# An adaLN block on one Trainium2 core: the modulation weights in three loads, and a new order of masks, transposes and gate rows at the start

## The chip, the cores and the metric

The kernel runs on one core of a Trainium2 chip. A core has five engines that run their own instruction streams and meet through semaphores: TensorE (PE, matmuls; its weight loads are shown as PEld), VectorE (DVE), ScalarE (ACT), GpSimd (POOL) and SyncE (SP), which here issues nearly all transfers between the chip's memory and the core's. The metric is the time of one execution on the device in microseconds (us); the median of three runs of the kernel before is 355.87 us.

## The reference

Two samples of 2048 tokens with 256 features go through one transformer block whose normalisations are modulated by a condition vector.

```
mod = (silu(c) @ wmod).reshape(2, 6, 1, 256)        # wmod: 256 x 1536
sa, ca, ga, sb, cb, gb = the six parts of mod
ga, gb = sign(.) * max(|.|, 0.25)                   # the two gates
h = layernorm(x) * (1 + ca) + sa
x = x + ga * linear_attention(h, W_qkv, W_out)      # 16 heads, rope, elu(.)+1 features
h = layernorm(x) * (1 + cb) + sb
x = x + gb * ffn(h)                                 # per sample one of 8 experts, 256-1024-256, relu
```

The linear attention of a head forms `kv = sum over tokens of k_feat * v` and `k_sum`, and divides `q_feat @ kv` by `q_feat . k_sum`.

## The kernel before

The order of work is written out by hand, one stream for each engine; semaphores (`s_...`) hold it together. A sample has four chunks of 512 tokens (`NC = 4`), and each chunk four tiles of 128 tokens (`TPC = 4`). For each chunk DVE takes the statistics of x (`norm_stats`, lines 724 and 728), POOL makes the reciprocal deviation of them (`norm`, lines 364 to 372), and x is normalised into `xhat`: chunk 0 of sample 0 on DVE (line 736), all later chunks on ACT (`normalise_first`, line 528). PE transposes `xhat` into the PSUM tile `psT` (`turn`, line 1048: eight transposes against the identity `ident`). ACT evacuates it with shift and scale (`modulate`, line 540) to `hfull`, and for all chunks but the first to a rounded copy `hhi`; POOL forms the rest `hlo` (line 385). PE multiplies with the weights of keys into `psK` and of queries into `psQ`. For the first chunk this is one product in plain fp32 (`k_product`, line 1092; `q_product`, line 1121), for later chunks three products of split operands (line 1016). DVE and POOL do the rotary embedding (`k_products` 770/771, `q_products` 748/749, `k_rope` 406/407, `q_rope` 390/391), ACT takes exp and relu (570/571, 564/565), DVE joins them to the features, and PE sums key features times `xhat` into `psG` (`kth`, line 1138).

The change lies in the first 30 us, where the modulation is made of `wmod`, which stands in the tile `rawcat` in six blocks of 256 columns. Blocks 0 and 1 (shift and scale of the attention) are loaded first (semaphore `CMODA`), blocks 2 to 5 (first gate, shift and scale of the ffn, second gate) in one later load (`CMODB`). PE uses them so:

- `mod_columns(0)` (line 1028): blocks 0 and 1 as columns, for `modulate`; eight products with two output columns each.
- `spread_masks` (line 1172): four small products of the head mask `mh` with `ident`, into `psK`; ACT copies them to the tile `spread` (line 586). `spread` is needed much later (line 1164).
- `gate_rows(0)` and `gate_rows(1)` (line 1070): blocks 2 and 5 as rows, into `psG[:, 1]`; DVE makes the gates of both (`gate_parts` 804/806, `gates` 812).
- `shift_scale_rows` (line 1060): blocks 0 and 1 as rows, into `psG[:, 0]`; ACT copies them to `rowmod` (`mod_row`, line 593).
- `mod_columns(1)`: blocks 3 and 4 as columns, at the third chunk.

In the profile each fp32 matmul shows as two instructions, so `gate_rows(0)` is four rows of the trace, `k_product(0,0)` sixteen.

SP issues the loads in the order of its stream; all of them go to one queue (q1 of the page). ACT issues the first chunk of x and the key and query weights `wqk` on another. Before the first product PE runs three matmuls on zeros (`warm_up`, line 1055).

Of the kernel before, what the change touches and what calls it, by code (L numbers as in the profile page):

```python
# [28 lines left out]
ACT = mybir.ActivationFunctionType  # L29
AX = mybir.AxisListType  # L30

P = 128
HP = P // 2
B, T, D = 2, 2048, 256
HEADS, HD = 16, 16
HALF = HD // 2
TILE = 32
# [4 lines left out]
NC = T // CH  # L42
# [10 lines left out]
EARLY = [(b, 0) for b in range(1, B)]  # L53
TURN2 = (4, 6, 8, 10)
LAG2 = 4
NCONST = 15
S_KEYS = (0, 1, 0, 1)
K_PARTS = [[slice(0, TPC)]] * (NC - 1) + [[slice(0, TPC // 2), slice(TPC // 2, TPC)]]
KP = sum(map(len, K_PARTS))
# [4 lines left out]
def build(nc, x, wqk, wv, wout, wr, br, w1, b1t, w2, b2, c_t, wmod, eye, ropeq, ropek, mask_kv, mask_h, out):  # L64
    with ExitStack() as ctx:
# [9 lines left out]
        ident = sb("ident", [P, P])  # L75
# [183 lines left out]
        def rows(ap):  # L259
            return ap.rearrange("(k p) n -> p k n", p=P)  # L260
# [27 lines left out]
        def tiles(c):  # L288
            return slice(TPC * c, TPC * (c + 1))
# [1 line left out]
        def toks(c):  # L291
            return slice(CH * c, CH * (c + 1))

        (CQK, CEYE, CCT, CMODA, CMODB, CRQ0, CRQ1, CRQ2, CRQ3, CRK, CWV, CWO, CMK, CMH, CWR) = range(NCONST)


        @block.sync
        def _(sp):
            def load(sb_ap, dram_ap, which):
                sp.dma_start(sb_ap, dram_ap).then_inc(s_const[which], 16)  # L300


            load(ct[:], c_t, CCT)
            load(wmod_sb[:, :, 0:2 * D], rows(wmod)[:, :, 0:2 * D], CMODA)
            load(ident[:], eye, CEYE)
            sp.wait_ge(s_ini, 1)
            load(mh[:, 0:HEADS], mask_h, CMH)
            sp.dma_start(xres[:, 0, tiles(1), :], xv[0, :, tiles(1), :]).then_inc(s_x[1], 16)
            load(wmod_sb[:, :, 2 * D:], rows(wmod)[:, :, 2 * D:], CMODB)
            load(rk[:], ropek, CRK)  # L310
            load(rq[:, 0, :, :], ropeq[:, 0, :, :], CRQ0)
            sp.dma_start(xres[:, 0, tiles(2), :], xv[0, :, tiles(2), :]).then_inc(s_x[2], 16)
            load(wout_sb[:], rows(wout), CWO)
            load(rq[:, 1, :, :], ropeq[:, 1, :, :], CRQ1)
            sp.dma_start(xres[:, 0, tiles(3), :], xv[0, :, tiles(3), :]).then_inc(s_x[3], 16)
            load(rq[:, 2, :, :], ropeq[:, 2, :, :], CRQ2)
            load(rq[:, 3, :, :], ropeq[:, 3, :, :], CRQ3)
            load(wv_sb[:], rows(wv), CWV)
            load(mkv[:], mask_kv, CMK)
            load(wr_sb[:], rows(wr), CWR)  # L320
            load(br_sb[:], br.rearrange("(a e) -> a e", a=1), CWR)
            for c in range(NC):

                sp.wait_ge(s_mv[0], c + 1)
                sp.dma_start(xres[:, 1, tiles(c), :], xv[1, :, tiles(c), :]).then_inc(s_x[c], 16)
            for b in range(B):
                sp.wait_ge(s_idx, b + 1)
                if b == 0:
                    sp.wait_ge(s_rows, 1)
                    sp.wait_ge(s_grows, 2)  # L330
                else:
                    sp.wait_ge(s_w2, b * NF)
                    sp.wait_ge(s_w1, b * NF)
                    sp.wait_ge(s_gb2, b)
                e = sp.value_load(topi[0:1, 0:1], min_val=0, max_val=E - 1)
                sp.dma_start(w1raw, w1[e].rearrange("(k p) n -> p k n", p=P)).then_inc(s_wl[0], 16)
                sp.dma_start(b1c[:, b, :], b1t[e]).then_inc(s_wl[1], 16)
                sp.dma_start(w2raw, w2[e].rearrange("(f p) n -> p f n", p=P)).then_inc(s_wl[2], 16)
                if b == 0:
                    sp.wait_ge(s_km, B * KP)  # L340
                sp.dma_start(b2row[:], b2[e].partition_broadcast(P)).then_inc(s_wl[3], 16)
            stores = [(c // NC, tiles(c % NC)) for c in range(B * NC - 1)]
            stores += [(B - 1, slice(t, t + TPC // 2)) for t in (NT - TPC, NT - TPC // 2)]
            for i, (b, t) in enumerate(stores):
                sp.wait_ge(s_out, i + 1)
                sp.dma_start(ov[b, :, t, :], xres[:, b, t, :]).then_inc(s_st, 16)
            sp.wait_ge(s_st, 16 * len(stores))
# [158 lines left out]
        def _(act_e):  # L506
# [73 lines left out]
            def spread_masks():  # L580

                act_e.wait_ge(s_mask, 1)
                act_e.wait_ge(s_pini, 4 + NC)
                for r in range(TPC):
                    rows = slice(r * TILE, (r + 1) * TILE)
                    last = act_e.activation(spread[rows, r, :], psK[rows, 0, 0:P], ACT.Copy)
                last.then_inc(s_mask, 1)

            def mod_row(b):
# [22 lines left out]
            def relu(t):  # L612
# [4 lines left out]
                if t >= 2:  # L617
                    act_e.wait_ge(s_a, t - 1)
                act_e.activation(act[t % 2][:], psT[:, t % 2, :], ACT.Relu,  # L619
                                 bias=b1c[:, b, f:f + 1]).then_inc(s_act, 1)  # L620

            spread_masks()
            modulate(0, 0, 0)
            normalise_first(0, 1)
            for b in range(B):

# [78 lines left out]
        def _(dve):  # L705
# [193 lines left out]
            dve.tensor_copy(wqk_hi[:], wqk_raw).then_inc(s_wqk_hi, 1)  # L899
            norm_stats(0, 0, 1)  # L900
            norm_stats(0, 0, 2)
            gate_parts()
            gates(0)
            dve.wait_ge(s_ini, 2)
            for b in range(B):

                for c in range(NC):
                    if c == NC - 1 and b >= 1:
                        route_index(b - 1)
                    if (b, c) not in EARLY:  # L910
                        k_products(b, c)
                    if c == NC - 1 and b == 0:
                        norm_stats(0, b + 1, 1)
                        mod_columns(1)
# [95 lines left out]
        def _(pe):  # L1010
# [45 lines left out]

            def shift_scale_rows():

                for k in range(KD):
                    mm = pe.matmul(psG[:, 0, :], sTb[:, k, :], wmod_sb[:, k, 0:2 * D], start=(k == 0),  # L1060
                                   stop=(k == KD - 1))
                mm.then_inc(s_rows, 1)

            def gate_rows(g):

                pe.wait_ge(s_sTb, B)
                pe.wait_ge(s_const[CMODB], 16)
                src = (2, 5)[g]
                for k in range(KD):
                    mm = pe.matmul(psG[:, 1, g * D:(g + 1) * D], sTb[:, k, :],  # L1070
                                   wmod_sb[:, k, src * D:(src + 1) * D], start=(k == 0), stop=(k == KD - 1))
                mm.then_inc(s_grows, 1)
# [11 lines left out]
            def k_product(b, c):  # L1084
                j = S_KEYS[c]
                if (b, c) == (0, 0):
                    pe.wait_ge(s_mask, 2)
                    pe.wait_ge(s_hT[0], 1)
                    pe.wait_ge(s_const[CQK], 16)
                    for r in range(TPC):  # L1090
# [76 lines left out]
            def spread_masks():  # L1167

                pe.wait_ge(s_const[CMH], 16)
                pe.wait_ge(s_const[CEYE], 16)  # L1170
                for r in range(TPC):
                    mm = pe.matmul(psK[r * TILE:(r + 1) * TILE, 0, 0:P], mh[:], ident[:], start=True, stop=True)
                mm.then_inc(s_mask, 1)

            def out_product(b, c):
# [50 lines left out]
            warm_up(3)  # L1226
            pe.wait_ge(s_silu, 3)
            mod_columns(0)
            spread_masks()
            turn(0, 0, 0)  # L1230
            gate_rows(0)
            for b in range(B):

                for c in range(NC):
# [2 lines left out]
                        mod_columns(1)  # L1237
                    if (b, c) not in EARLY:
                        k_product(b, c)
                        if (b, c) == (0, 0):  # L1240
                            gate_rows(1)
                        if c + 1 < NC:
                            turn(0, b, c + 1)
                    if c == NC - 1 and b >= 1:
                        route_scores(b - 1)
                    q_product(b, c)
# [121 lines left out]
```

## Time and profile before

| | |
|---|---|
| median of three runs | 355.87 us (355.86 to 355.99) |
| the profiled execution | 356.51 us, its span 354.7 us |
| PE busy | 334.5 us, 94% of the span |
| DVE, POOL, ACT busy | 248.1, 175.0, 161.0 us |
| chain that ended last, by engine | PE 57%, DVE 14%, ACT 10%, POOL 7%, issue 7%, DMA 2% |
| transfers | 18.31 MB, of which most of the inputs in the first 26 us, at 300 to 420 GB/s |

The profile is one execution with every instruction's start and duration. Its span is 1.8 us shorter than the time of that execution, which is 0.64 us longer than the median. PE is busy nearly always, but the first 40 us are a sequence of waits between the engines, and a later stage of the kernel starts only when they are through. A wait is charged to the semaphore event that came last. The clock column (PEclk) is the rate granted to TensorE as a share of 2.4 GHz: 1.00 is 2.4 GHz, 0.50 is 1.2 GHz.

### The profile page before, as it was taken

How to read it: one execution, taken by the hardware profiler on the slowest of the kernel's cores; microseconds unless marked ns; L12 is line 12 of the kernel's file. 1: busy time of each engine (PE TensorE's matmuls, PEld its weight loads, DVE VectorE, ACT ScalarE, POOL GpSimd, SP SyncE). 2: the span in 40 equal slices, each digit the busy share in tenths (PEclk: the TensorE clock that was granted, in tenths of full speed). 3: DMA queues.
4: the chain of work that ended last, by engine and by line, in shares of the span. 5: the costliest groups of instructions: out<-in, count | busy, mean ns of one | idle time of the engine just before them, and what ended most of it. 6: DMA issues, size and time to landing. Idle time of an engine off the chain costs nothing.

```text
span 354.7 us, 5538 instructions
## 1 busy us (share of the span) xinstructions
PE 334.5 (94%) x2110; PEld 289.6 (82%) x2110; DVE 248.1 (70%) x410; ACT 161.0 (45%) x280; POOL 175.0 (49%) x180
## 2 busy tenths in 40 slices
PE   8899996999989888989999999999999999999996
PEld 4659795777877776678989899999999999999996
DVE  4576799759576677967899973747978796474442
ACT  1559654573668984145288422233432222222220
POOL 2447888279779575297999500004990740000000
PEclk9699999999999999999999999999999999999999
DMA  8990100000000007000000026100101001010011
GB/s 263 384 342 5 58 2 0 0 2 1 2 1 2 0 2 252 0 3 0 2 0 3 0 91 222 61 0 0 63 0 61 0 3 59 2 59 2 0 59 61
DMA packets 14620, 18.31 MB, mean 52 GB/s; under 512 B 1538, under 2 KB 12674, under 8 KB 14594
## 3 DMA queue, kind: packets, MB, share of 16 engines
q1 hardware_dynamic: 13794, 16.90, 14.2%
q10 hardware_dynamic: 800, 1.05, 0.9%
q8 instruction: 17, 0.28, 0.3%
q14 instruction: 9, 0.07, 0.1%
HBM read 13.76 MB, written 4.19 MB: 51 GB/s over the span
## 4 chain that ended last, share of the span: by engine, by line
PE 57%; DVE 14%; ACT 10%; POOL 7%; issue 7%; DMA 2%; SPq 1%; DVEq 0%; ACTq 0%; POOLq 0%
PE psT L1016 21%; PE psQ L1016 13%; PE psK L1016 11%; PE psQ L1184 3%; DMA rawcat<-wmod 2%; PE psG L1138 2%; PE psG L1184 2%; ACT hhi L540 2%; DVE a L868 2%; ACT hfull L540 2%; DVE stats L724 2%; PE psK L1092 1%; POOL hlo L385 1%; ACT uk L570 1%; POOL qs L400 1%
## 5 line engine op out<-in xcount | busy, mean ns | idle before, releaser
L619 ACT ACTIVATE act<-psT,b1c 128x512 f32<-128x512 f32 x64 | 43.9, 687 | 112.1 <-PE psT L1016 81.5
L868 DVE CAST a_late<-act 128x512 fp32r<-128x512 f32 x32 | 17.1, 535 | 31.9 <-ACT act L619 31.9
L412 POOL TENSOR_TENSOR w1split<-rawcat,w1split 128x256 fp32r<-128x256 f32 x16 | 15.0, 943 | 46.7 <-ACT w1split L603 46.7
L1016 PE MATMUL psT<-h2hi_even,w1split 128*128 128x512 f32 x128 | 35.7, 401 | 1.5 <-DVE h2lo_even L856 1.5
L1016 PE MATMUL psT<-h2hi_odd,w1split 128*128 128x512 f32 x128 | 35.2, 397 | 0.0
L868 DVE CAST a<-act 128x512 fp32r<-128x512 f32 x32 | 22.6, 705 | 18.0 <-ACT act L619 17.9
L1138 PE MATMUL psG<-xhat,kf 128*128 128x257 f32 x128 | 29.6, 383 | 4.4 <-DVE kf L778 3.4
L870 DVE TENSOR_TENSOR a<-act,a 128x512 fp32r<-128x512 f32 x32 | 32.5, 1016 | 1.1
L1138 PEld LDWEIGHTS psG<-xhat,kf 128*128 128x128 f32 x128 | 23.8, 189 | 9.8 <-DVE kf L778 5.2
L870 DVE TENSOR_TENSOR a_late<-act,a_late 128x512 fp32r<-128x512 f32 x32 | 28.6, 895 | 1.1
L1016 PEld LDWEIGHTS psT<-h2hi_even,w1split 128*128 128x128 f32 x128 | 22.1, 190 | 4.8 <-DVE h2lo_even L856 1.9
L724 DVE BATCH_NORM_STATS2 stats<-xres 128x6 f32<-128x256 f32 x64 | 22.3, 411 | 4.6 <-DMA xres<-x 4.4
L431 POOL TENSOR_TENSOR xres<-xres,gb_b 128x1024 f32<-128x1024 f32 x8 | 21.0, 2660 | 8.9 <-DVE gb_b L862 8.9
L1016 PEld LDWEIGHTS psT<-h2hi_odd,w1split 128*128 128x128 f32 x128 | 22.0, 190 | 2.9
L1016 PE MATMUL psK<-w2hi,a 128*128 128x256 f32 x128 | 23.7, 283 | 0.0
L1016 PE MATMUL psK<-w2hi,a_late 128*128 128x256 f32 x128 | 23.6, 282 | 0.0
L1016 PE MATMUL psQ<-w2hi,a_late 128*128 128x256 f32 x128 | 23.6, 282 | 0.0
L1016 PE MATMUL psQ<-w2hi,a 128*128 128x256 f32 x128 | 23.6, 282 | 0.0
L385 POOL TENSOR_TENSOR hlo<-hfull,hhi 128x1024 fp32r<-128x1024 f32 x7 | 16.6, 2369 | 12.2 <-ACT hhi L540 12.2
L1016 PEld LDWEIGHTS psK<-w2hi,a 128*128 128x128 f32 x128 | 20.9, 190 | 1.5 <-issue 0.2
L1016 PEld LDWEIGHTS psK<-w2hi,a_late 128*128 128x128 f32 x128 | 21.0, 191 | 1.3
L1016 PEld LDWEIGHTS psQ<-w2hi,a 128*128 128x128 f32 x128 | 20.9, 191 | 1.2
(163 smaller groups left out, 851.9 us busy)
## 6 DMA issues: line engine op xcount, KB each, us to landing
rawcat<-w SPq DMA_DIRECT2D x4, 1024.0 KB, 6.1
xres<-x SPq DMA_DIRECT2D x7, 512.0 KB, 9.4
out<-xres SPq DMA_DIRECT2D x7, 512.0 KB, 2.9
rq<-ropeq SPq DMA_DIRECT2D x4, 512.0 KB, 10.3
rawcat<-wmod SPq DMA_DIRECT2D x1, 1024.0 KB, 8.5
xres<-x ACTq DMA_DIRECT2D x1, 512.0 KB, 3.7
rawcat<-wmod SPq DMA_DIRECT2D x1, 512.0 KB, 5.7
tq<-wqk ACTq DMA_DIRECT2D x1, 512.0 KB, 6.9
```

What stands on the lines that cost most here:

```text
L385: pool.tensor_tensor(hlo[j][:], hfull[j][:], hhi[j][:].bitcast(F32), ALU.subtract).then_inc(s_hlo, 1)
L400: pool.tensor_tensor(qs[c % 2][:], qf[:, :, toks(c)], rwide[c % 2].unsqueeze(1).to_broadcast([P, 2, CH]), ALU.mult).then_inc(s_qs, 1)
L412: pool.tensor_tensor(w1split[:, f, 1, :, :], w1raw[:, :, at], w1split[:, f, 0, :, :].bitcast(F32), ALU.subtract).then_inc(s_w1, 1)
L431: pool.tensor_tensor(v, v, gb_b2[:].unsqueeze(1).to_broadcast([P, TPC, D]), ALU.add).then_inc(s_xb, 1)
L540: last = act_e.activation(h[:, k, :], turn_ps(n, b, c)[:, k, :], ACT.Identity, bias=modcol[:, b, SA, k:k + 1], scale=modcol[:, b, CA, k:k ...
L619: act_e.activation(act[t % 2][:], psT[:, t % 2, :], ACT.Relu, bias=b1c[:, b, f:f + 1]).then_inc(s_act, 1)
L724: last = dve.bn_stats(stats[:, i, r, :], xres[:, b, TPC * c + r, :])
L868: dve.tensor_copy(ahi[t % RING], act[t % 2][:]).then_inc(s_ahi, 1)
L870: dve.tensor_tensor(alo[t % RING], act[t % 2][:], ahi[t % RING].bitcast(F32), ALU.subtract).then_inc(s_a, 1)
L1016: mm = pe.matmul(ps, lhs[k][a], rhs[k][r], start=first and j == 0, stop=last and j == len(passes) - 1, skip_group_check=shared)
L1138: mm = pe.matmul(psG[:, f, 0:D + 1], kf[c % 2][:, r, f * P:(f + 1) * P], xhat[c][:, r, :], start=(c == 0 and r == 0), stop=(c == NC - 1 an ...
L1184: mm = pe.matmul((psG, psQ)[c % 2][:, r // 2, (r % 2) * D:(r % 2 + 1) * D], qs[c % 2][:, f, r * P:(r + 1) * P], kvw[:, f, :], start=(f == ...
```

## The change

The load of blocks 2 to 5 is cut in two. Block 2, the first gate's, gets its own semaphore (`CGATE`) and is issued ahead of chunk 1 of x; blocks 3 to 5 follow chunk 1 and the table `rk`. On PE the first transposes come ahead of the masks, the masks go to `psG` instead of `psK`, and `gate_rows(1)` comes behind the transposes of chunk 1 instead of ahead of them. ACT evacuates the first transposes before it copies the masks. On DVE `gate_parts` and `gates(0)` come behind the key products of the first chunk. The wait for the copied masks (`s_mask` at 2) moves from `k_product(0,0)` to `shift_scale_rows`, which overwrites their place in `psG`.

```diff
-NCONST = 15
+NCONST = 16
...
             load(mh[:, 0:HEADS], mask_h, CMH)
+            load(wmod_sb[:, :, 2 * D:3 * D], rows(wmod)[:, :, 2 * D:3 * D], CGATE)
             sp.dma_start(xres[:, 0, tiles(1), :], xv[0, :, tiles(1), :]).then_inc(s_x[1], 16)
-            load(wmod_sb[:, :, 2 * D:], rows(wmod)[:, :, 2 * D:], CMODB)
             load(rk[:], ropek, CRK)
+            load(wmod_sb[:, :, 3 * D:], rows(wmod)[:, :, 3 * D:], CMODB)
             load(rq[:, 0, :, :], ropeq[:, 0, :, :], CRQ0)
...
-                    last = act_e.activation(spread[rows, r, :], psK[rows, 0, 0:P], ACT.Copy)
+                    last = act_e.activation(spread[rows, r, :], psG[rows, 0, 0:P], ACT.Copy)
...
+            modulate(0, 0, 0)
             spread_masks()
-            modulate(0, 0, 0)
             normalise_first(0, 1)
...
             norm_stats(0, 0, 2)
-            gate_parts()
-            gates(0)
             dve.wait_ge(s_ini, 2)
...
                         k_products(b, c)
+                    if (b, c) == (0, 0):
+                        gate_parts()
+                        gates(0)
...
             def shift_scale_rows():
 
+                pe.wait_ge(s_mask, 2)
                 for k in range(KD):
...
-                pe.wait_ge(s_const[CMODB], 16)
+                pe.wait_ge(s_const[(CGATE, CMODB)[g]], 16)
...
                 if (b, c) == (0, 0):
-                    pe.wait_ge(s_mask, 2)
                     pe.wait_ge(s_hT[0], 1)
...
-                    mm = pe.matmul(psK[r * TILE:(r + 1) * TILE, 0, 0:P], mh[:], ident[:], start=True, stop=True)
+                    mm = pe.matmul(psG[r * TILE:(r + 1) * TILE, 0, 0:P], mh[:], ident[:], start=True, stop=True)
...
             mod_columns(0)
+            pe.wait_ge(s_const[CEYE], 16)
+            turn(0, 0, 0)
             spread_masks()
-            turn(0, 0, 0)
             gate_rows(0)
...
                         k_product(b, c)
+                        if c + 1 < NC:
+                            turn(0, b, c + 1)
                         if (b, c) == (0, 0):
                             gate_rows(1)
-                        if c + 1 < NC:
-                            turn(0, b, c + 1)
```

PE's stream from the modulation columns to the rows of shift and scale, in the kernel before (L1172 are the masks, L1070 the gate rows, L1048 the transposes, L1092 and L1121 the first key and query products):

```order
L1028 MATMUL psQ<-sT,rawcat 128x2 x8
L1172 MATMUL psK<-ident,mh 32x128 x4
L1048 MATMUL psT<-ident,xhat 128x128 x8
L1070 MATMUL psG<-rawcat,qf 128x256 x2
L1092 MATMUL psK<-tq,hfull 128x256 x8
L1070 MATMUL psG<-rawcat,qf 128x256 x2
L1048 MATMUL psT<-ident,xhat 128x128 x8
L1121 MATMUL psQ<-hfull,tq 128x512 x4
L1060 MATMUL psG<-rawcat,qf 128x512 x2
```

The same stretch of PE's stream in the changed kernel, where the lines count two or three higher (L1174 are the masks, L1073 the gate rows, L1050 the transposes):

```order
L1030 MATMUL psQ<-sT,rawcat 128x2 x8
L1050 MATMUL psT<-ident,xhat 128x128 x8
L1174 MATMUL psG<-ident,mh 32x128 x4
L1073 MATMUL psG<-rawcat,qf 128x256 x2
L1094 MATMUL psK<-tq,hfull 128x256 x8
L1050 MATMUL psT<-ident,xhat 128x128 x8
L1073 MATMUL psG<-rawcat,qf 128x256 x2
L1123 MATMUL psQ<-hfull,tq 128x512 x4
L1063 MATMUL psG<-rawcat,qf 128x512 x2
```

The masks went behind the first transposes, and the second gate rows behind the second transposes; nothing was added to PE's stream or taken from it.

SP's stream of loads, from the first part of `wmod` to chunk 2 of x, in the kernel before (`rawcat<-wmod 128x2x1024` is blocks 2 to 5, L308 is chunk 1 of x, L312 chunk 2):

```order
L300 DMA rawcat<-wmod 128x2x512
L300 DMA ident<-eye 128x128
L300 DMA mh<-mask_h 128x16
L308 DMA xres<-x 128x4x256
L300 DMA rawcat<-wmod 128x2x1024
L300 DMA rk<-ropek 128x512
L300 DMA rq<-ropeq 128x1024
L312 DMA xres<-x 128x4x256
```

The same stretch of SP's stream in the changed kernel (`128x2x256` is block 2, `128x2x768` blocks 3 to 5; L309 and L313 are chunks 1 and 2 of x):

```order
L300 DMA rawcat<-wmod 128x2x512
L300 DMA ident<-eye 128x128
L300 DMA mh<-mask_h 128x16
L300 DMA rawcat<-wmod 128x2x256
L309 DMA xres<-x 128x4x256
L300 DMA rk<-ropek 128x512
L300 DMA rawcat<-wmod 128x2x768
L300 DMA rq<-ropeq 128x1024
L313 DMA xres<-x 128x4x256
```

A quarter of the large load now stands ahead of chunk 1 of x, and three quarters behind `rk`; from `rq` on the order is as it was, one issue later.

## Rows read from the trace of the kernel before

**Rows 1.** The chain that ended last, in order of time: start, us, what.

```profile
3.46 8.49 DMA rawcat<-wmod
...
14.14 5.10 PE psK L1092 x16
```

**Rows 2.** Timeline, 0 to 26 us: start, us, engine, line, out<-in, count [idle before <-releaser].

```profile
8.90 0.43 PE L1172 MATMUL psK<-ident,mh 128*32 128x128 f32 x8
...
9.26 1.09 PE L1048 MATMUL psT<-ident,xhat 128*128 128x128 f32 x8
9.39 1.11 ACT L586 ACTIVATE spread<-psK 32x128 f32<-32x128 f32 x4 [6.12 <-PE psK L1172]
...
9.84 1.40 DVE L724 BATCH_NORM_STATS2 stats<-xres 128x6 f32<-128x256 f32 x4
10.53 1.45 ACT L540 ACTIVATE hfull<-psT,modcol 128x512 f32<-128x512 f32 x2
...
12.10 2.05 PE L1070 MATMUL psG<-rawcat,qf 128*128 128x256 f32 x4 [1.74 <-DMA rawcat<-wmod]
...
13.63 2.08 ACT L528 ACTIVATE xhat<-xres,nmr,rstd 128x256 f32<-128x256 f32 x4 [1.65 <-POOL nmr L372]
13.94 5.30 PE L1092 MATMUL psK<-tq,hfull 128*128 128x256 f32 x16
...
16.93 0.38 DVE L728 BATCH_NORM_AGGREGATE mv<-stats 128x2 f32<-128x6 f32 x4
...
19.07 1.03 PE L1070 MATMUL psG<-rawcat,qf 128*128 128x256 f32 x4
...
19.94 1.04 PE L1048 MATMUL psT<-ident,xhat 128*128 128x128 f32 x8
20.14 0.69 DVE L804 TENSOR_SCALAR qf<-psG 128x512 f32<-128x512 f32 x1 [2.83 <-PE psG L1070]
...
20.81 3.60 PE L1121 MATMUL psQ<-hfull,tq 128*128 128x512 f32 x8
...
24.25 1.88 PE L1060 MATMUL psG<-rawcat,qf 128*128 128x512 f32 x4
```

**Rows 3.** Windows: us, PE busy and instructions, granted clock, DMA share, GB/s.

```profile
7.00:10.40 3.40, 3.35 (x33) 1.00 1.07 380
10.40:12.10 1.70, 0.01 (x1) 0.53 1.03 405
14.00:17.00 3.00, 3.00 (x9) 0.50 1.07 373
```

**Rows 4.** Narrow windows: us, PE busy, PEld busy, granted clock, DMA share, GB/s.

```profile
10.50:10.60 0.10, 0.00 (x0) 0.00 (x0) 0.56 1.10 451
...
17.30:17.40 0.10, 0.10 (x2) 0.05 (x1) 0.80 1.09 358
```

**Rows 5.** DMA issues at 2.2 and 2.8 us: KB, us to landing.

```profile
mh<-mask_h SPq DMA_DIRECT2D x1, 8.0 KB, 6.1
xres<-x SPq DMA_DIRECT2D x1, 512.0 KB, 6.6
```

**Rows 6.** Timeline, 2 to 30 us: issues, and where the chunks meet again.

```profile
2.18 0.61 SPq L300 DMA_DIRECT2D mh<-mask_h  x1
...
2.84 0.58 SPq L308 DMA_DIRECT2D xres<-x  x1
...
23.00 1.23 DVE L770 TENSOR_TENSOR tk<-psK,rk 128x1024 f32<-128x1024 f32 x1
...
23.94 2.37 POOL L385 TENSOR_TENSOR hlo<-hfull,hhi 128x1024 fp32r<-128x1024 f32 x1 [4.70 <-ACT hhi L540]
...
25.28 1.21 DVE L748 TENSOR_TENSOR tq<-psQ,rq 128x1024 f32<-128x1024 f32 x1
...
26.16 2.42 ACT L593 ACTIVATE rowmod<-psG 64x512 f32<-64x512 f32 x4 [0.34 <-PE psG L1060]
...
28.84 1.06 ACT L570 ACTIVATE uk<-tk 128x1024 f32<-128x1024 f32 x1 [0.26 <-POOL tk L407]
```

More of the change, by code:

```diff
@@ L292, in toks @@
             return slice(CH * c, CH * (c + 1))
-        (CQK, CEYE, CCT, CMODA, CMODB, CRQ0, CRQ1, CRQ2, CRQ3, CRK, CWV, CWO, CMK, CMH, CWR) = range(NCONST)
+        (CQK, CEYE, CCT, CMODA, CGATE, CMODB, CRQ0, CRQ1, CRQ2, CRQ3, CRK, CWV, CWO, CMK, CMH, CWR) = range(NCONST)
         @block.sync
```

## The prediction

> **What bounds the kernel now.** The page gives PE 94% of the span, so over the whole kernel little can be had; the change touches only the first 30 us, and these have to be read by themselves. I read first the chain of waits, there the part before 20 us. It goes through the large load of `wmod` (issued at 3.46, 8.49 us to its end) and then through the first key product (5.10 us) [rows 1]. Second the timeline of the same stretch: after the first transposes (9.26) PE does nothing until the first gate rows at 12.10, and the profile puts 1.74 us of that down to the load [rows 2]. PE's stream is in order, so the key product, whose operands ACT had ready at 10.53 + 1.45 = 11.98, stands behind the gate rows and starts at 13.94; the next gate rows (19.07), transposes (19.94), query product (20.81) and shift/scale rows (24.25) follow without a gap [rows 2]. Third the granted clock: 2.4 GHz until 10.5 us, 1.2 GHz from then to 17.34, 2.4 GHz again for good. The windows around both changes show it: 0.56 as the mean of 10.5 to 10.6, so the fall at about 10.51, and 0.80 as the mean of 17.3 to 17.4, so the return at about 17.34 [rows 4]; in between PE is idle once and then busy at 0.50 (second and third window of [rows 3]). The reader should see two things that lie on top of each other: a wait of 1.74 us, and work of 5.2 us at half the clock right behind it.
>
> From 20 us on each chunk's key and query work is handed from ACT to POOL and back; at 28.84 ACT takes the first key exponential, having waited 0.26 for POOL after the copies of the shift/scale rows (26.16 + 2.42 = 28.58) [rows 6]. What arrives there earlier, all later chunks take over: the remaining loads were issued long before.
>
> **The change part by part.** Times are those of the profiled execution: 356.51 us, its span 354.7. The runs' median is 0.64 below, so I take the gain off 355.87.
>
> *The load.* Block 2 is 256 KB of the 1024, issued where chunk 1 of x was, behind the head mask. That one lands at 2.18 + 6.1 = 8.3 [rows 5, 6]. At 380 GB/s [rows 3] 262 kB take 0.69 us, so block 2 lands at about 9.0; if it shares its time with chunk 1, no later than chunk 1's 2.84 + 6.6 = 9.44 plus 0.69, that is 10.13 [rows 5, 6]. Both lie ahead of its use at 10.5.
>
> *The same load seen from chunk 1 of x.* It lands at most 0.69 later, 10.13. DVE took its statistics from 9.84 [rows 2], so they start up to 0.29 later, and ACT's normalised chunk, 13.63 + 2.08 = 15.71 [rows 2], ends at up to 16.0. Ahead of chunk 2 of x stand the same bytes as before in one issue more; I take its statistics to end at 17.31 as now (16.93 + 0.38) [rows 2].
>
> *First transposes and masks.* The transposes could start no sooner than where the masks stood, 8.90, and start at 9.26 now [rows 2]; I keep 9.26, with 10.35 as their end. ACT no longer does the 1.11 us of mask copies ahead of the evacuation [rows 2], which moves from 10.53 to 10.4 and ends at 11.85. The masks cost PE 0.36 (8.90 to 9.26), of which the tail of the transposes covers a part: the gate rows start at about 10.55.
>
> *First gate rows.* At the lower clock they take 13.94 - 12.10 = 1.84 [rows 2]. The key product starts at 12.4 instead of 13.94, 1.54 sooner. The mask copies that it no longer waits for were done at 10.5 and cost nothing.
>
> *The key product, and the clock.* At 2.4 GHz one instruction of this shape takes (19.94 - 19.07) / 4 = 0.2175, from the second gate rows; with 1.73 us at that rate (17.34 to 19.07) 7.95 of the 16 instructions are done there, so the other 8.05 took 3.40 us, 0.422 each [rows 2, 4]. What it costs now depends on when the clock comes back, which the trace of before can't show for a PE that starts work as the clock falls. Its ends: no slow stretch at all (10.51), or the return where it is now (17.34). I take the middle, 13.9: the slow stretch now begins with an idle engine and will begin with a loaded one, so I expect it to be clearly shorter, though not gone. Then 1.5 us at 0.422 make 3.6 instructions, the other 12.4 take 2.7, and the product ends at 16.6 instead of 19.07. That is 2.47 us, 1.54 from the wait and 0.93 from the clock. Chunk 1 (16.0 at the latest) is ready by then.
>
> *Second gate rows behind the transposes.* Both take 0.87 [rows 2], so the query product starts at 16.6 + 1.74 = 18.34 (before 20.81), still 2.47 earlier. The transposes alone start at 16.6 against 19.94: ACT's evacuation and POOL's rest come 3.34 earlier, POOL's at 20.6 instead of 23.94 [rows 2, 6]. ACT's copies of the shift/scale rows hang on the query product: 26.16 - 2.47 = 23.69, end 26.11. POOL is done by then (28.82 - 3.34 = 25.5), so ACT's wait of 0.26 is gone and the exponential starts at 26.11 instead of 28.84. That is 2.7 us.
>
> *DVE.* The first key products come ahead of the gates, from 17.31 on instead of 23.00. They take 25.28 - 23.00 = 2.3, the gates 23.00 - 20.14 = 2.9 [rows 2, 6], so the query's turn comes at 22.5, with the query product through at 21.8; before it came at 25.28. That is 2.8 earlier, so DVE keeps pace and stays off the path. If chunk 2 were late by more than some 0.1 us, DVE would trail the others, but the features wait for ACT's exponential anyway.
>
> *The moved wait.* PE waits for the mask copies ahead of the shift/scale rows at 21.8. ACT does them behind the evacuation, 11.85 + 1.11 = 13.0: hidden by 8 us.
>
> Sum: 2.7 us, a span of 352.0, and 355.87 - 2.7 = 353.2 us.
>
> **A rule weighed against the row.** The clock fell at 10.51, 0.16 us after the last transpose, though PE was busy 3.35 of the 3.40 us from 7.0 to 10.4 [rows 3]; what it did there were the two-column products, the masks and the transposes. The Trainium skill, "TensorE: Matmul & The Clock Gate", section "Why this matters for your kernels", says that pauses between bursts of matmuls bring the lower clock; by that alone the closed pause would keep the clock up, which is the case of 353.2 - 0.6 = 352.6 below. The same page, section "Part 4: PE-mode transpose", says that transposes do not count as PE work in the same way; by that the clock falls after the change too, and the sum stays. The row speaks for the second.
>
> The same page, section "What's actually happening", says that the monitor behind the clock runs on by itself and does not restart with the kernel; by that the return could lie elsewhere in every execution and the time would scatter over the cases below. The three runs of before lie within 0.13 us, which does not show it.
>
> **The rivals.**
>
> *A later return of the clock.* Before, it came after 17.34 - 12.10 = 5.24 us of matmuls [rows 2, 4]. If it takes just as long from 10.55, it comes at 15.8: 8.1 instructions slow, 7.9 fast, end at 17.5, gain 1.57 + 0.26 = 1.8, 354.0 us. If it comes at 17.34 as now, the product ends at 18.3, gain 1.0, 354.8 us. For it: the row; against it: one case only, and an idle time ahead of it that may have counted.
>
> *No fall.* The gate rows end at 11.4, the key product runs 11.9 to 15.3 (16 x 0.2175), and the transposes of chunk 1 wait for ACT until 16.0. The query product then starts at 17.8, 3.0 earlier; with 0.26, 3.3: 352.6 us.
>
> *It doesn't do what it says.* Block 2 lands no sooner than the whole load did, since the queue interleaves its transfers, and the gate rows stay at 12.10. Then only ACT's wait of 0.26 goes: 355.6 us. Against it: chunk 1, of 512 KB and issued earlier than the large load, landed 2.5 us ahead of it (9.44 against 11.95).
>
> *Slower: the clock stays down.* The masks and gate rows keep PE thinly loaded at the lower clock, and the return comes as far behind 17.34 as I put it ahead, 20.8. The key product is all slow (16 x 0.422, end 19.15), the transposes too, the query product starts at 21.7 instead of 20.81. ACT's copies end 0.9 later, 29.48 against an exponential at 28.84: 0.6 to 0.7 slower, 356.5 us. It decides from a return at about 19.5 on. For it: the clock fell once with PE busy; against it: no row shows it staying low through 8 us of matmuls.
>
> **How the numbers follow.** Forecast 0.50; return after 5.24 us 0.17; return unmoved 0.10; no fall 0.05; load late, or the gain swallowed by a later wait that I don't see, 0.13; slower 0.05. The range of 352.5 to 354.9 takes in the first four, 0.82. About 0.7 us, 0.2%, is what a measurement of this kernel can tell from no change. The first four are all faster by more: 0.82, and with part of the swallowed cases 0.84; same 0.11; slower 0.05.
>
> **What would show it.** The changed profile should have: no wait for `wmod` at the first gate rows, which start at 10.4 to 10.7; the key product from about 12.4; a clock that falls at 10.5 and returns near 13.9; second transposes near 16.6; the copies of the shift/scale rows near 23.7 without POOL behind them; everything after 30 us as before, 2.7 us earlier. A return at 15.8 or later, or a stretch after 30 us that has become longer, would make the number wrong.

## The result, and the profile after

The changed kernel took 354.23 us (median of 20 runs, 353.62 to 355.80) against 355.94 for the kernel before (20 runs, 355.40 to 356.92): a ratio of 0.9955, interval 0.9946 to 0.9965. The forecast was 353.2 with a range of 352.5 to 354.9. Faster, as forecast (the interval lies wholly below 1), and inside the range, but by 1.7 us, half a percent, and not by 2.7.

The profiled execution of the changed kernel took 355.58 us (span 353.8). Its chain of waits answers to [rows 1]; the columns are start, us and what:

```profile
9.32 1.81 PE psT L1050 x8
11.13 0.59 PE psG L1174 x8
11.71 2.01 PE psG L1073 x4
13.72 4.31 PE psK L1094 x16
18.03 0.89 PE psT L1050 x8
...
21.87 2.87 POOL hlo L386
24.73 1.72 POOL tk L407
26.45 1.27 POOL tk L408
...
27.75 1.06 ACT uk L571
```

The large load is gone from this stretch of the chain, as forecast: transposes, masks, gate rows and key product follow each other. By the timeline, whose starts differ a little from the chain's, the second transposes come at 17.87 where [rows 2] have 19.94; the first key exponential comes at 27.75 where [rows 6] have 28.84. So 2.1 us are won on PE, and only 1.1 arrive at ACT. Two things stand out. The first transposes take 1.95 us on the timeline and 1.09 in [rows 2]: the clock is already low. And POOL's rest of chunk 1 takes 2.87 where [rows 6] have 2.37.

The windows that hold the two changes of the clock in this execution (us, PE busy, and in brackets the instructions, granted clock, DMA share, GB/s):

```profile
8.00:9.00 1.00, 1.00 (x9) 0.76 1.10 367
15.00:16.00 1.00, 1.00 (x5) 0.83 1.13 383
```

It fell at 8.5 and returned at 15.3, not at 10.5 and 17.3 as in [rows 4]. A second profile of the same kernel (354.27 us, span 352.5) has it elsewhere again. Its windows:

```profile
9.00:10.00 1.00, 0.84 (x6) 0.72 1.09 376
12.00:13.00 1.00, 1.00 (x4) 0.57 1.01 404
```

Here the fall is at 9.4 and the return at 12.9. The stretch lay elsewhere in each of these executions, and it can be short or long. Each run lists the mean clock of its span, and the executions fall into kinds by it: a longer slow stretch makes a lower mean. Mean times in us, with the number of executions:

| kernel | clock 0.988-0.990 | 0.993-0.995 | 0.998-1.0 |
|---|---|---|---|
| before (85 executions) | 356.08 (84; from 355.14 to 357.04) | none | 353.87 (1) |
| changed (both series) | 355.48 (8) | 354.19 (18) | 353.69 (6) |
| loads alone | 355.49 (1) | 353.73 (4) | 352.93 (2) |
| order alone | 355.91 (12) | none | none |
| gates behind the query products | 355.40 (6) | 354.05 (6) | none |
| gates behind the features | 355.86 (4) | 354.62 (6) | 354.17 (2) |
| gate part undone | 355.65 (1) | 354.00 (5) | 352.96 (1) |
| loads alone, second gates moved | none | 352.05 (4) | 351.44 (1) |
| gate part undone, second gates moved | 353.45 (3) | 352.33 (2) | 351.08 (1) |

The kernel before nearly always pays the long slow stretch; the changed one does so in 8 of 32 executions. Among executions that pay it in full, the change gives only 0.6 us (356.08 against 355.48), and among those without it 0.2 (353.87, a single execution, against 353.69). Most of the 1.7 us is the clock.

### The profile page after: what moved, and what is told of

Its sections match the earlier page's. It is cut to its first block, busy times and chain, and to the rows that moved or that the text cites. A ratio compares the mean times of both kernels' runs of the same rounds, so it can differ in the third digit from the quotient of the medians.

```text
span 353.8 us, 5540 instructions
## 1 busy us (share of the span) xinstructions
PE 334.4 (95%) x2110; PEld 289.9 (82%) x2110; DVE 250.2 (71%) x410; ACT 160.9 (45%) x280; POOL 176.2 (50%) x180
## 4 chain that ended last, share of the span: by engine, by line
PE 58%; DVE 15%; ACT 10%; POOL 8%; issue 7%; DMA 2%; SPq 0%; DVEq 0%; ACTq 0%; POOLq 0%
PE psT L1018 21%; PE psQ L1018 13%; PE psK L1018 11%; PE psQ L1186 3%; PE psG L1140 2%; PE psG L1186 2%; ACT hhi L541 2%; DVE a L869 2%; ACT hfull L541 2%; DMA rawcat<-wmod 2%; PE psT L1050 2%; DVE stats L725 2%; POOL hlo L386 1%; ACT uk L571 1%; POOL qs L401 1%
## 5 line engine op out<-in xcount | busy, mean ns | idle before, releaser
L386 POOL TENSOR_TENSOR hlo<-hfull,hhi 128x1024 fp32r<-128x1024 f32 x7 | 17.1, 2439 | 10.1 <-ACT hhi L541 10.1
```

Source lines behind the costliest of these rows:

```text
L386: pool.tensor_tensor(hlo[j][:], hfull[j][:], hhi[j][:].bitcast(F32), ALU.subtract).then_inc(s_hlo, 1)
```

## The experiments

Ratios are to the kernel before, run beside it on the same chip, with their 95% intervals. The kernels of different paragraphs were not all run beside each other.

**The kernel before once more.** No edit.

> The kernel before, unchanged, for the mean granted clock of each of its executions. Theory 1 (the moment at which the clock falls and returns lies elsewhere in each execution, against a fixed start of the work): the mean clock takes two or three values between 0.989 and 1.0, and the time goes with it, from about 355.4 at the highest clock to 356.5 to 356.9 at 0.990. Rival (the slow stretch belongs to the order of the work and is the same each time): 0.990 in all executions, and the scatter of 1.5 us has another source.

Median 355.73, ratio 1.0003 (0.9991 to 1.0015). All twelve executions had 0.989 or 0.990, so the rival was right about the mean clock; but in the two executions that have a profile the difference in time is nevertheless the clock's. The profile of this series shows the fall at about 7.9 and the return at about 14.7, the second gate rows at 17.96 (19.07 in [rows 2]) and the key exponential at 27.73 (28.84 in [rows 6]). Of these 1.1 us 1.0 comes back in the time: 355.48 against 356.51. So the execution profiled for the forecast was one in which the slow stretch lies badly. And the pause of PE that the change was to close isn't there in this execution: the first transposes, from 10.53 on, run at the low clock, and the first gate rows follow them at 12.29 without a wait for the load. That the whole scatter of 355.30 to 356.79 is the clock's is likely and not shown.

**Loads alone.** The kernel before with the new SP order and the gate rows' own semaphore:

```diff
+            load(wmod_sb[:, :, 2 * D:3 * D], rows(wmod)[:, :, 2 * D:3 * D], CGATE)
             sp.dma_start(xres[:, 0, tiles(1), :], ...)
-            load(wmod_sb[:, :, 2 * D:], rows(wmod)[:, :, 2 * D:], CMODB)
             load(rk[:], ropek, CRK)
+            load(wmod_sb[:, :, 3 * D:], rows(wmod)[:, :, 3 * D:], CMODB)
...
-                pe.wait_ge(s_const[CMODB], 16)
+                pe.wait_ge(s_const[(CGATE, CMODB)[g]], 16)
```

> The kernel before with only the three loads of the modulation weights and their order on SP; masks, transposes, gate rows and gates where they were. Theory 2: the first gate rows no longer wait (10.5 instead of 12.1) and nothing new meets POOL's rest, so 0.8 to 1.5 faster than the kernel before, that is 354.4 to 355.1, most of what the whole change gives. Rival (the loads are only half of it, the order on PE the other half): 0.4 to 0.8 faster, 355.1 to 355.5.

Median 353.65 (7 runs), ratio 0.9931 (0.9917 to 0.9945): 2.2 us below the kernel before, more than theory 2 asked for and, by the ratios (0.9955 for the whole change), more than the whole change gives. Six of seven executions had a mean clock of 0.993 or more. Its profile (an execution at 0.990, 355.49 us) shows the gates in their old place; the columns are start, us, engine, line, operation and operands:

```profile
11.59 1.91 PE L1071 MATMUL psG<-rawcat,qf 128*128 128x256 f32 x4
...
20.48 1.38 DVE L813 SCALAR_TENSOR_TENSOR gate<-qf 64x512 f32<-64x512 f32 x2
...
22.83 2.37 POOL L386 TENSOR_TENSOR hlo<-hfull,hhi 128x1024 fp32r<-128x1024 f32 x1 [3.33 <-ACT hhi L541]
...
25.14 1.30 POOL L407 TENSOR_TENSOR tk<-tk,uk 128x512 f32<-128x512 f32 x1
...
27.73 1.06 ACT L571 ACTIVATE uk<-tk 128x1024 f32<-128x1024 f32 x1 [0.25 <-POOL tk L408]
```

The gates take 1.38 while POOL waits for ACT, and then POOL's rest takes 2.37 and the rotation 1.30. The second transposes come 1.0 us later than in the changed kernel's profile, yet the exponential starts at the same 27.73: the changed order gains that on PE and gives all of it back on POOL.

**Order alone.** The changed kernel with blocks 2 to 5 in one load behind chunk 1 of x, as before (the load edit above, reversed).

> The changed kernel with the two loads of the kernel before (blocks 2 to 5 in one, behind chunk 1 of x); the new order on PE, ACT and DVE stays. Theory 2: the gate rows wait until about 12.1 as before; the transposes of chunk 1 come 0.87 earlier, but POOL and DVE lose 0.9 to 1.0 on each other, so no difference from the kernel before, within 0.3. Rival (by the prediction's sum): 0.26 faster, POOL's rest at 2.4 us.

Median 355.72, ratio 1.0002 (0.9990 to 1.0014), all twelve executions at 0.989 or 0.990. No difference, as theory 2 expected; the gate rows stood at 12.10, the rest took 2.86 and the first rotation 1.75. The rival's 0.26 lies inside the interval, but its condition, a rest of 2.4 us, was not met. With the loads alone in 6 of 7 executions at the better clocks and the order alone in none of 12, the shorter slow stretch comes from the early load.

How the load does it can only be argued from the profiles of all these kernels. Eight show the long stretch. In seven of them, with the early load or without it, the clock fell at 7.9 to 8.7 us, and PE then stood still for 0.34 us at most. In the eighth, the profile of the forecast, it fell at 10.5 and the pause of 1.74 lay behind. The six short stretches, all in kernels with the early load, began at 9.0 to 10.6, with PE at work from 9.2 on. So the closed pause seems to shorten the stretch where the clock falls late; where it falls early, the stretch stays long.

**Gates behind the query products.**

```diff
                         gate_parts()
-                        gates(0)
...
                         q_products(b, c)
+                    if (b, c) == (0, 0):
+                        gates(0)
```

> The changed kernel with one thing moved: DVE makes the first sample's gates behind the first query products instead of ahead of them. Theory 2 (the gates, which DVE now makes while POOL forms the rest of chunk 1, slow both down: 3.44 us for the gates against 1.38 before, 2.87 for the rest against 2.37, 1.75 for the first key rotation against 1.30): the rest takes 2.4 again, the rotation 1.3, POOL hands over 0.9 to 1.0 earlier, and executions at the same mean clock are 0.7 to 1.0 faster than the changed kernel's (353.7 at 1.0, 354.2 at 0.994, 355.6 at 0.990); at 0.990 only about 0.35, as ACT's copies of the shift and scale rows are then last. Rival (the whole shortfall against the forecast is the clock): no difference at the same clock, within 0.2.

Median 354.68, ratio 0.9964 (0.9949 to 0.9979). At the same clock it is 0.1 (0.990) to 0.15 (0.994) faster than the changed kernel, not 0.7 to 1.0: theory 2 was right about POOL's durations and wrong about what they weigh. From its timeline:

```profile
22.04 2.35 POOL L386 TENSOR_TENSOR hlo<-hfull,hhi 128x1024 fp32r<-128x1024 f32 x1 [2.41 <-ACT hhi L541]
...
24.36 1.28 POOL L407 TENSOR_TENSOR tk<-tk,uk 128x512 f32<-128x512 f32 x1
...
25.69 3.44 DVE L813 SCALAR_TENSOR_TENSOR gate<-qf 64x512 f32<-64x512 f32 x2
26.85 1.73 POOL L391 TENSOR_TENSOR tq<-tq,uq 128x512 f32<-128x512 f32 x1
```

The rest and the key rotation are back at 2.35 and 1.28, but the gates still take 3.44, now against the query rotation (1.73 instead of 1.30). POOL has ended the key rotations at 26.89, and ACT its copies of the shift and scale rows at 27.55, so 0.66 us of what POOL won wait for ACT.

**Gates behind the key features.**

```diff
                     if (b, c) == (0, 0):
+                        gates(0)
                         norm_stats(0, b, NC - 1)
```

> The changed kernel with the first sample's gates behind the first key features on DVE, where POOL has nothing to do for 2 us. Theory 2b (gates and POOL's work slow each other, but of the 1 us lost on POOL only 0.35 lies on the path, since ACT's copies of the shift and scale rows end 0.35 before POOL): neither the rest of chunk 1 nor the rotations are slowed, the gates take 1.4, and executions are 0.3 to 0.4 faster than the changed kernel's at the same mean clock (353.4 at 1.0, 353.9 at 0.994, 355.2 at 0.990); that is more than the gates behind the query products gave (0.15), as these slowed the query rotation and the features. Rival (theory 2 in full): 0.7 to 1.0 faster. Rival (clock alone): within 0.2.

Median 354.69, ratio 0.9965 (0.9950 to 0.9981), and by kinds 0.4 to 0.5 slower than the changed kernel; every theory missed. (One of the four had a mean clock of 0.988.) Its profile (354.62 us, mean clock 0.994) says where it went:

```profile
26.07 1.06 ACT L571 ACTIVATE uk<-tk 128x1024 f32<-128x1024 f32 x1
...
29.26 1.38 DVE L813 SCALAR_TENSOR_TENSOR gate<-qf 64x512 f32<-64x512 f32 x2
...
30.67 1.41 DVE L725 BATCH_NORM_STATS2 stats<-xres 128x6 f32<-128x256 f32 x4
...
34.82 1.09 POOL L373 TENSOR_TENSOR nmr<-consts,mrs 128x4 f32<-128x4 f32 x1
```

The exponential starts at 26.07, and the gates take their 1.38 undisturbed. But everything behind them on DVE is late, and an instruction of POOL that takes 0.20 elsewhere takes 1.09, beside DVE's first query features (34.64 to 35.85). POOL's key rotation of chunk 1 waits behind it. The cost was only moved to the next meeting of the two engines.

**Shift and scale rows first.** The same, and `shift_scale_rows()` on PE ahead of `q_product(0,0)`.

> The kernel with the gates behind the features, and on PE the shift and scale rows ahead of the first query product, so that ACT's copies of them no longer wait for it. Theory 2b: POOL's chain is then last, 8.9 us behind the second transposes' start instead of 9.8 to 9.9 in the changed kernel: 0.9 to 1.0 faster than the changed kernel at the same mean clock (352.8, 353.3, 354.6), 0.5 to 0.6 faster than the kernel with the gates behind the features. Rival: DVE or chunk 2 of x (its statistics end at 17.3 whatever PE does) is last by then, and at the highest clock there is no more than 0.3 on top.

Median 358.21, ratio 1.0048 (1.0031 to 1.0065): slower than before. Up to the first key exponential the theory was right: it starts at 25.34, 8.90 behind the second transposes (16.44), where the changed kernel has 26.30 in the profile below. But the query product is later, and DVE's and POOL's work meet once more. The gates take 3.58 in this place, the statistics of chunk 3 start at 33.11, and PE waits 3.84 us for the key products of chunk 1. The clock falls in that pause:

```profile
34.00:36.00 2.00, 0.00 (x0) 1.00 0.02 6
36.00:38.00 2.00, 0.69 (x3) 0.59 0.79 259
38.00:40.00 2.00, 2.00 (x11) 0.50 0.00 2
```

Five of the nine executions have a mean clock of 0.986 or less like this one (358.39 on average); the other four, at 0.989 or 0.990, take 357.33, and are slower than the kernel before as well.

**Gates first on DVE, PE as changed.** DVE's part alone undone: `gate_parts()` and `gates(0)` ahead of the first key products.

> The changed kernel with only DVE's part undone: the gates ahead of the first key products again, while PE keeps the second gate rows behind the second transposes. Theory 2: the gates still run into POOL's rest, and the key products, now behind them, end at about 23.7 at 0.994, where POOL wants them, so POOL's rotation ends no sooner: the same as the changed kernel at the same clock within 0.2. Rival (the order on DVE alone is what costs): 0.5 to 0.8 faster, as the loads alone.

Median 358.25, ratio 1.0064 (1.0040 to 1.0089). Both theories missed by 4 us. From its timeline and windows:

```profile
23.33 1.23 DVE L771 TENSOR_TENSOR tk<-psK,rk 128x1024 f32<-128x1024 f32 x1
...
25.76 1.30 POOL L407 TENSOR_TENSOR tk<-tk,uk 128x512 f32<-128x512 f32 x1 [3.01 <-DVE uk L772]
```

```profile
26.00:28.00 2.00, 2.00 (x16) 0.83 0.14 40
28.00:30.00 2.00, 2.00 (x11) 0.50 0.00 0
```

The gates still meet POOL's rest, and the key products stand behind them until 25.7. The next key product on PE writes the same PSUM tile, so PE waits 2.38 us for them too, until 25.83, and the clock falls a second time at about 27.3, with PE at work again. The exponential starts at 28.34 here, 2.04 later than in the changed kernel's profile below, and another 1.8 us are lost behind it. So here, with the transposes ahead of the second gate rows, the gates have to come behind the key products; the parts of the change hang together.

**The gate part undone on both engines.** Second gate rows ahead of the second transposes, gates ahead of the key products; loads, masks and ACT's order as changed.

> The changed kernel with the gate part undone: the second gate rows ahead of the second transposes on PE, and the gates ahead of the first key products on DVE, as before; loads, masks behind the first transposes, and ACT's order stay changed. Theory 2: the gates then run while POOL waits, as with the loads alone, so it is as fast as these, 352.9 at a clock of 1.0, 353.7 at 0.994, 355.4 at 0.990 within 0.2, and 0.5 to 0.8 faster than the changed kernel at 1.0 and 0.994; the masks' new place gives nothing. Rival: the masks and transposes cost or give something of their own, and it differs from the loads alone by over 0.3 at the same clock.

Median 353.96 (7 runs), ratio 0.9941 (0.9919 to 0.9963). At 0.994 it is 0.2 faster than the changed kernel and 0.3 slower than the loads alone; at 1.0, with one execution, it equals the loads alone and is 0.7 faster than the changed kernel; its one execution at 0.989, with 355.65, is 0.2 slower than the changed kernel's. So the gate part costs 0.2 to 0.7 at the better clocks, and nothing is seen of it at the low one. Whether the masks' new place costs the rest at 0.994 is left open by so few executions.

**The changed kernel once more.**

> The changed kernel once more, for a profile at another mean clock than the first (0.990, return at 15.3) and for more executions of each kind. Theory 1: at 0.994 the clock falls near 10.5, returns near 14, the second transposes start near 16.6, the first key exponential at 26.4 to 26.5, POOL being last by 0.3 to 0.4 as its rest takes 2.9 and its first rotation 1.75; at 1.0 the exponential comes at about 25.9. The time is the exponential's start plus 327.7 to 327.8 in all of them, as in the kernel before (28.84 and 356.51; 27.73 and 355.48). Rival: the first 28 us differ with the clock, but the total doesn't follow.

Median 354.22 (12 runs), ratio 0.9955 (0.9938 to 0.9973), as in the first series. From the profile at 0.995:

```profile
9.16 1.68 PE L1050 MATMUL psT<-ident,xhat 128*128 128x128 f32 x8 [0.34 <-DVE xhat L737]
...
11.36 1.86 PE L1073 MATMUL psG<-rawcat,qf 128*128 128x256 f32 x4
...
13.05 3.62 PE L1094 MATMUL psK<-tq,hfull 128*128 128x256 f32 x16
...
16.50 1.04 PE L1050 MATMUL psT<-ident,xhat 128*128 128x128 f32 x8
...
20.50 2.35 POOL L386 TENSOR_TENSOR hlo<-hfull,hhi 128x1024 fp32r<-128x1024 f32 x1 [1.22 <-ACT hhi L541]
20.95 4.15 DVE L813 SCALAR_TENSOR_TENSOR gate<-qf 64x512 f32<-64x512 f32 x2
...
22.82 1.74 POOL L407 TENSOR_TENSOR tk<-tk,uk 128x512 f32<-128x512 f32 x1
23.59 2.43 ACT L594 ACTIVATE rowmod<-psG 64x512 f32<-64x512 f32 x4 [1.20 <-PE psG L1063]
24.52 1.74 POOL L408 TENSOR_TENSOR tk<-tk,uk 128x512 f32<-128x512 f32 x1
...
26.30 1.06 ACT L571 ACTIVATE uk<-tk 128x1024 f32<-128x1024 f32 x1 [0.28 <-POOL tk L408]
```

The second transposes at 16.50 and the copies at 23.59 are where the forecast had them (16.6 and 23.69). POOL has lost 0.88 us on its two rotations against the gates' 4.15, and is last by 0.28. The exponential's start plus 328.0 is the time here, plus 327.8 in the first profile, 327.7 and 327.75 in those of before: in these four the first 28 us decide, within 0.3.

But the chain that ended last in this execution goes neither through PE nor through that exponential. Up to the rest of chunk 2 it is DVE's, from the landing of chunk 2 of x on (start, us and what; "issue" at 21.02 lies within the first gate instruction):

```profile
5.86 9.66 DMA xres<-x
...
15.54 1.42 DVE stats L725 x4
...
17.36 1.11 DVE tk L771
...
20.95 0.07 DVE gate L813
21.02 2.40 issue
23.42 1.69 DVE gate L813
...
25.14 1.23 DVE tq L749
...
27.57 1.30 POOL tq L391
28.87 2.23 POOL tq L392
31.09 2.33 POOL hlo L386
```

The long gates hold up DVE's query products until 25.14, and POOL waits 1.31 us for these before it can rotate the queries. ACT had its part of the rest of chunk 2 ready at 30.98, so the two paths end within 0.1 us of each other, and PE's order is no longer all that bounds this execution.

**The second sample's gates.** The chain of all the kernels above goes through DVE, in most of them from about 47 to 61 us, and there through the second gates, which also run against POOL (0.69 + 1.69 us in the loads-alone kernel). They need only be made before the fourth query features overwrite their inputs. Three kernels have them behind the third query features, ahead of the wait for the key sums:

```diff
-                    if c == 2 and b == 0:
-                        gates(1)
...
+                if b == 0:
+                    gates(1)
                 dve.wait_ge(s_rowmod, b + 1)
```

On the kernel with the rows first:

> As the one before, and the second sample's gates, which take 2.40 on DVE at 51 us in the chain that ended last, moved behind the third query features, where DVE waits 1.7 us for the key sums. Theory: the chain from 47 to 61 us is DVE's, so 2.4 us leave it and 1.0 to 1.4 of them go into the wait: 1.5 to 2.4 faster than the one before. Rival: POOL or PE is nearly as late there, and no more than 0.7 comes of it.

Median 355.51, ratio 0.9982 (0.9969 to 0.9995): 2.7 us below its neighbour by the medians, but 1.8 at a mean clock of 0.990 (355.52 against 357.33) and 1.7 at 0.986 and below (356.72 against 358.39), within the expectation; the rest is that three of twelve executions, not five of nine, have the lowest clocks. On the loads alone:

> The kernel before with the three loads alone, and the second sample's gates behind the third query features; the order at the start as before. Theory: what the second gates give does not hang on the start, so it is as much below the three loads alone (352.9 at 1.0, 353.7 at 0.994) as the kernel with both is below its own neighbour, 1.5 to 2.4. Rival: no more than 0.7.

Median 352.08 (5 runs), ratio 0.9876 (0.9857 to 0.9896), the lowest median of the study. At 0.994 it is 1.7 below the loads alone, within the expectation. On the kernel with the gate part undone:

> The kernel with the gate part undone, and the second sample's gates behind the third query features. Theory: 1.5 to 1.7 below its neighbour without the last, as with the loads alone (352.1 at 0.995 against 353.7): 351.4 at 1.0, 352.1 at 0.994. Rival: under 0.7.

Median 352.89 (6 runs), ratio 0.9906 (0.9877 to 0.9935); half of its executions had 0.990, hence the median. At 0.994 it is 1.7 below its neighbour as well. What the chain shows in the loads-alone kernel without the move, and then with it on DVE's timeline:

```profile
49.95 0.69 DVE gate L813
50.66 1.69 DVE gate L813
52.38 1.42 DVE stats L725 x4
...
60.42 3.75 PE psG L1139 x16
```

```profile
59.48 1.39 DVE L813 SCALAR_TENSOR_TENSOR gate<-qf 64x512 f32<-64x512 f32 x2
```

The gates left the chain and now take 1.39 in a pause of DVE.

## Why the prediction came out as it did

*The load, and the wait.* Right. Block 2 was issued at 2.72 and took 5.9 us to land, 8.6 against the 9.0 of the estimate; chunk 1 of x landed at 10.1, as worked out; no wait for `wmod` is left at the gate rows. But the 1.54 us that the forecast took from the wait are those of an execution whose clock falls late: in the second profile of the kernel before there was no such wait, as its slow transposes filled the time. Loads alone and order alone show that this part carries the gain.

*Transposes, masks, gate rows.* The gate rows started at 11.4 and 11.6 in the two profiles, not at 10.55, since the clock was already low during the transposes there (1.7 to 1.9 us instead of 1.09). The step took the fall at 10.51 for a fixed point; it was one execution's.

*The clock.* The choice of the middle, a return at 13.9, describes one kind of execution, the commonest (18 of 32, by the mean clock). In the profile of the kernel with the gates behind the features, which is the same up to there, the clock fell at 10.6 and returned at 14.0, and the second transposes started at 16.54 against the forecast's 16.6. In the changed kernel's second profile two errors cancel, which is luck: the key product starts later (13.05 instead of 12.4), the clock returns earlier (12.9), and the transposes come at 16.50. The forecast treated the return as one value and gave the rule that it lies elsewhere in each execution a sentence on its own, on the strength of three runs within 0.13 us. Twenty runs spread over 1.5 us. The Trainium skill's rule ("TensorE: Matmul & The Clock Gate", section "What's actually happening") is that the monitor behind the clock runs on by itself and doesn't restart with the kernel. The profiles agree with it: the fall came at 10.5, 7.9, 8.5 and 9.4 us in four executions of two kernels, with nearly the same work ahead of it.

The forecast also read its row for the transposes as what lets the clock fall. In nine of the fourteen profiles the fall came ahead of the first transposes (7.9 against 10.53 in the second profile of the kernel before, 8.5 against 9.18 in the first of the changed one), so there they can't have been the cause.

*The base of the subtraction.* This is the step that cost most. The 2.7 us were worked out against an execution of 356.51 us, in which the slow stretch lies badly, and taken off the median of 355.87. Taken off the execution itself they give 353.8. The 0.64 us between the two was stated and then treated as an offset that carries over; it was the very quantity that the change acts on.

*DVE keeps pace and stays off the path.* This step failed. It gave the gates and their parts 2.9 us, their length before, when POOL waited beside them, and had the query's turn come at 22.5. It came at 25.31 and 25.14, about as late as before (25.28). In the new place the gates meet POOL's rest and rotations. The gates alone took 3.44 and 4.15 instead of 1.38, POOL's rotations 1.75 and 1.74 instead of 1.30, so that POOL was done at 26.26 in the second profile and not at 25.5; and there the chain that ended last went through the gates.

The Trainium skill says in "SBUF — State Buffer", section "Who interferes with whom", that a VectorE instruction with two inputs in SBUF contends with a GpSimd instruction that reads SBUF, and that one with a single SBUF input, outside the two-port modes, doesn't. The trace agrees on who meets whom: the gates have both inputs in SBUF, while the key products with one input in PSUM ran beside the rest at 2.37 in the kernel before. The same section of the Trainium skill calls the shared ports an exclusive lock. The trace agrees with that too, though both engines' instructions look longer: in the second profile the first gate instruction (20.95, 2.45 us) ends 0.55 behind the rest (20.50 to 22.85), the first rotation 1.16 behind that gate instruction, the second gate instruction (23.42, 1.69) 0.55 behind that rotation, and the second rotation 1.15 behind that. Alone they take 0.69 and 1.30: each waits out the other's instruction, in turn. The trace of before already held the pattern, in the second gates on the chain (0.69 and 1.70).

The exponential came at 26.30 instead of 26.11, 0.19 late. Another 0.30 us up to 354.27 were lost behind it: at the start of the last key sums (59.14 against 61.57 before) the gain is 2.43, 0.30 short of the forecast's 2.73, and at the end 2.24. Where the last 0.19 went isn't settled.

*The sum of the misses.* 0.64 from the base, 0.19 from POOL, 0.30 behind: 1.13 us. The forecast's 353.2 is 353.14 unrounded (355.87 - 2.73), and with the 1.13 that makes the 354.27 of this execution, one of the kind near the median. What the forecast had wrong of the clock cancelled in it.

*The rivals.* A return after 5.24 us of work had 354.0, close to the measured median, but not for its reason. No fall in the whole stretch, 352.6, happens in 6 of 32 executions by the mean clock and gives 353.7; none of them was profiled, and that DVE's chain holds them up is likely and not shown. The clock staying down, the slower rival, did not occur in this kernel; a second fall did in two experiments, each time behind a pause of PE.

## What to carry to other kernels

Ask of every profile how far its execution stands from the median, and why, before a gain is taken off either: a term that varies from run to run may be the term that the change moves. When an instruction moves in time on one of VectorE and GpSimd, list what the other does in that window; durations read in the old place don't hold if both have their operands in SBUF. And undo a change part by part: here the new load order alone gave at least as much as the whole.

## What the runs showed of the hardware

With nearly the same work ahead of it, the clock fell at 7.9 to 10.6 us, and in some executions, by their mean clock, not at all; the changed kernel's times spread over 2.3 us (353.51 to 355.80). A pause of PE of 2.38 us in the middle of dense work was followed by a fall 1.5 us after PE had resumed in one kernel, and the clock fell within a pause of 3.84 us in another. VectorE instructions with two SBUF inputs and GpSimd instructions took turns, each waiting out the other: 0.69 us became 1.68 to 2.89, and 1.30 became 1.74. A POOL instruction on 128x4 elements, 0.20 us alone, took 1.09 beside a VectorE instruction with two SBUF inputs.
